# A new order of TensorE, ScalarE and VectorE work in the attention loop of an attention and mixture-of-experts kernel

## What was changed

Each engine's pass is put in another order, and some steps move to another pass.

- PE: `project`, `logits(g-1)`, `scores(g+2)`, `turn_h(g)`, `positions(g-1)`, `places(g-2)`; before it was `scores(g+2)`, `logits(g-1)`, `places(g-3)`, `project`, `turn_h(g)`, `positions(g-1)`. The projection is for `g` and not `g+1`.
- ACT: `normalize(g)` comes ahead of `x_sum(g+3)`; `project_out` ahead of `expert_weights`.
- DVE: `both(g+3)` is made two passes earlier, into the same two buffers; the expert weights of a row (`row_weights`) leave `route` and are made a pass later, their steps between others; `scaled_scores(g+1)` is ahead of `minus_mean(g+2)`; `x_variance` is ahead of the compares; `row_max` is split, with `minus_mean1` between its parts.
- `positions` waits for the read of `ps_p` (`pos_used`) and not for the end of the routing; `store_h` runs a tile later.

```diff
 # sync engine
-                if g >= 2:
-                    store_h(g - 2)
+                if g >= 3:
+                    store_h(g - 3)
 # TensorE
                 if g:
-                    pe.wait_ge(routed, g)
+                    pe.wait_ge(pos_used, g)
-            for g in range(N + 3):
+            for g in range(N + 2):
+                if g + TB < N:
+                    project(g // TB + 1, g % TB)
+                if 1 <= g <= N:
+                    logits(g - 1)
                 if g + 2 < N:
                     scores(g + 2)
-                if 1 <= g <= N:
-                    logits(g - 1)
-                if g >= 3:
-                    places(g - 3)
-                for c in ((0, 1) if g == 0 else (g + 1,)):
-                    if c + TB < N:
-                        project(c // TB + 1, c % TB)
                 if g < N:
                     turn_h(g)
                 if 1 <= g <= N:
                     positions(g - 1)
+                if 2 <= g < N + 2:
+                    places(g - 2)
 # ScalarE
                 if g < N:
                     x1_square(g)
+                if g + TB < N:
+                    project_out(g // TB + 1, g % TB)
                 if g >= 2:
                     expert_weights(g - 2)
-                for c in ((0, 1) if g == 0 else (g + 1,)):
-                    if c + TB < N:
-                        project_out(c // TB + 1, c % TB)
+                if g < N:
+                    normalize(g)
                 if g + 3 < N:
                     x_sum(g + 3)
-                if g < N:
-                    normalize(g)
 # VectorE, helpers
+            def row_weights(g):
+
+                u = g % 2
                 v.wait_ge(ew_done, g + 1)
-                chain.link(v.reciprocal(r8[:, 0:1], e8sum[u][:]))
-                chain.link(v.tensor_tensor(r8[:, 1:2], r8[:, 0:1], tanh_g[:, 1:2], ALU.mult))
+                t = chain.mark(v.reciprocal(r8[:, 0:1], e8sum[u][:]))
+                yield
+                chain.wait(t)
+                t = chain.mark(v.tensor_tensor(r8[:, 1:2], r8[:, 0:1], tanh_g[:, 1:2], ALU.mult))
+                yield
+                chain.wait(t)
 # VectorE, the new loop
+            for g in range(N + 3):
                 u, f = g % 2, g % 4
                 c = sc[u]
-                places = route(g - 2) if g >= 2 else iter(())
-
+                places = route(g - 2) if 2 <= g < N + 2 else iter(())
+                weighted = row_weights(g - 3) if g >= 3 else iter(())
+                picked = choose(g - 1) if 1 <= g <= N else iter(())
+                highest = row_max(g + 1) if g + 1 < N else iter(())
+
+                if g + 1 < N:
+                    scaled_scores(g + 1)
                 if g + 2 < N:
                     minus_mean(g + 2)
...
                 next(places, None)
+                next(weighted, None)
                 next(places, None)
-                next(places, None)
-                if g + 1 < N:
-                    both_at = both(g + 1)
-                next(places, None)
+                next(weighted, None)
                 if g + 2 < N:
                     chain.mark(x_variance(g + 2))
-                x1_variance(g).then_inc(var_ready, 1)
-                for _ in places:
-                    pass
-                if g + 1 < N:
-                    row_max(g + 1, both_at)
-                minus_mean1(g)
-                if g >= 1:
-                    for _ in choose(g - 1):
-                        pass
+                next(places, None)
+                next(weighted, None)
+                next(places, None)
+                if g < N:
+                    x1_variance(g).then_inc(var_ready, 1)
+                next(highest, None)
+                if g < N:
+                    minus_mean1(g)
+                next(highest, None)
+                next(places, None)
+                next(picked, None)
+                if g + 3 < N:
+                    both(g + 3)
+                for _ in picked:
                     pass
```

More of the change, by code:

```diff
@@ L210, in flamingo_moe @@
         x1_squared = sem("x1_squared")
+        both_made = sem("both_made")
         nbias_ready = sem("nbias_ready")
@@ L226, in flamingo_moe @@
         h_stored = [sem(f"h_stored{i}") for i in range(4)]
+        pos_used = sem("pos_used")
         spots_ready = sem("spots_ready")
@@ L347, in _ @@
                     load_kpm(b + 1)
-            for g in (N - 2, N - 1):
+            for g in range(N - 3, N):
                 store_h(g)
@@ L581, in expert_weights @@
                     s.wait_ge(ew_done, g)
+                if g >= 2:
+                    s.wait_ge(routed, g - 1)
                 s.activation(e8[:], top[u][:], ACT.Exp, bias=ntop[u][:], accum_out=e8sum[u][:])
@@ L744, in both @@
             def both(g):
+                if g % TB == 0 and g:
+                    key_mask(g // TB)
                 v.wait_ge(kpm_used, g // TB + 1)
-                return chain.mark(v.tensor_tensor(both_add[:, g % 2], mask_add[:, g % TB], kpm_add[:], ALU.add))
+                v.tensor_tensor(both_add[:, g % 2], mask_add[:, g % TB], kpm_add[:], ALU.add).then_inc(both_made, 1)
             def minus_mean1(g):
@@ L755, in minus_mean1, with row_max @@
                                 ).then_inc(nbias_ready, 1)
-            def row_max(g, both_at):
+            def row_max(g):
                 u = g % 2
@@ L761, in row_max @@
                 v.wait_ge(scores_used, g + 1)
-                chain.wait(both_at)
+                v.wait_ge(both_made, g + 1)
                 t = chain.mark(v.tensor_tensor_reduce(zb[u][:], zb[u][:], both_add[:, u], 1.0, -3.0e38, ALU.add,
                                                       ALU.max, c[:, 3:4]))
+                yield
                 v.wait_ge(norm_ready, g + 1)
@@ L773, in route @@
                 v.wait_ge(pos_done, g + 1)
-                t = chain.mark(v.scalar_tensor_tensor(q_[:], sel[u][:], -BIG, ps_p[:], ALU.mult, ALU.add))
+                v.scalar_tensor_tensor(q_[:], sel[u][:], -BIG, ps_p[:], ALU.mult, ALU.add).then_inc(pos_used, 1)
                 yield
-                chain.wait(t)
+                v.wait_ge(pos_used, g + 1)
                 t = chain.mark(v.scalar_tensor_tensor(key[:], q_[:], -float(E), expert_no[:], ALU.mult, ALU.subtract))
@@ L845, in _ @@
             scaled_scores(0)
-            row_max(0, both(0))
-            for g in range(N):
+            both(0)
+            both(1)
+            for _ in row_max(0):
+                pass
+            both(2)
+            for g in range(N + 3):
                 u, f = g % 2, g % 4
                 c = sc[u]
-                places = route(g - 2) if g >= 2 else iter(())
+                places = route(g - 2) if 2 <= g < N + 2 else iter(())
[4 more added lines that the diff above has]
+                    scaled_scores(g + 1)
@@ L852, in _ @@
                 if g + 2 < N:
                     minus_mean(g + 2)
-                if g + 1 < N:
-                    if (g + 1) % TB == 0:
-                        key_mask((g + 1) // TB)
-                    scaled_scores(g + 1)
                 next(places, None)
-                v.wait_ge(exp_done, g + 1)
-                t = chain.mark(v.reciprocal(c[:, 4:5], psum_p[:, u:u + 1]))
+                if g < N:
+                    v.wait_ge(exp_done, g + 1)
+                    t = chain.mark(v.reciprocal(c[:, 4:5], psum_p[:, u:u + 1]))
@@ L861, in _ @@
                 next(places, None)
-                chain.wait(t)
-                t = chain.mark(v.tensor_tensor(c[:, 5:6], c[:, 4:5], tanh_g[:, 0:1], ALU.mult))
+                if g < N:
+                    chain.wait(t)
+                    t = chain.mark(v.tensor_tensor(c[:, 5:6], c[:, 4:5], tanh_g[:, 0:1], ALU.mult))
                 next(places, None)
-                chain.wait(t)
-                v.wait_ge(x_squared, g + 1)
-                v.scalar_tensor_tensor(xb[f][:], zb[u][:], c[:, 5:6], xb[f][:], ALU.mult, ALU.add).then_inc(x1_ready, 1)
+                if g < N:
+                    chain.wait(t)
+                    v.wait_ge(x_squared, g + 1)
+                    v.scalar_tensor_tensor(xb[f][:], zb[u][:], c[:, 5:6], xb[f][:], ALU.mult, ALU.add).then_inc(x1_ready, 1)
@@ L881, in _ @@
-                minus_mean1(g)
-                if g >= 1:
-                    for _ in choose(g - 1):
-                        pass
-            for steps in (route(N - 2), choose(N - 1), route(N - 1)):
-                for _ in steps:
+                next(places, None)
+                next(weighted, None)
+                next(places, None)
+                if g < N:
+                    x1_variance(g).then_inc(var_ready, 1)
+                next(highest, None)
+                if g < N:
+                    minus_mean1(g)
```

## What the kernel has to compute

```python
# B=4, S=1024, H=1024, context width D=256, E=64 experts, I=384, top 8, CAP=256 tokens per expert
def attention(c, xn):                          # c: context, xn: layernorm(x)
    scores = (c @ Wq.T + bq) @ (c @ Wk.T + bk).T * 256 ** -0.5
    scores = scores * xn                       # elementwise, S x S
    scores = where(mask | key_padding_mask, -inf, scores)
    return softmax(scores)
x = x + tanh(g_xattn) * attention(ctx_512, layernorm(x))
h = layernorm(x)
probs = softmax(h @ gate_w.T);  w, sel = top_k(probs, 8);  w = w / sum(w)
pos = place of each (token, expert) in the expert's queue;  only pos < CAP is kept
x = x + tanh(g_ffn) * sum over kept experts of w * (silu(h @ wg) * (h @ wu)) @ wd
```

## The kernel as it stood

| what | value |
|---|---|
| median of 3 runs | 2001.27 us (1998.32 to 2002.17) |
| the profiled execution's own time | 2001.4 us |
| its span | 1999.7 us |
| PE busy | 1843.7 us (92%) |
| DVE busy | 1533.0 us (77%) |
| ACT busy | 1226.1 us (61%) |
| POOL busy | 1063.4 us (53%) |
| PE busy in slices 1 to 10 of 40 | 60 to 79%, second stage 90% or more |
| chain that ended last | PE 76%, issue 19%, POOL 2%, DVE 2%, ACT 1% |

### Profiler output for the unedited kernel

The page is one execution under the profiler, slowest core; times in us unless marked ns, Lnnn a source line. Parts: engine busy times, 40 slices in busy tenths (PEclk is TensorE's granted clock), DMA queues, the critical chain, the costliest instruction groups (busy, mean ns, idle before and its releaser), DMA issues.

```text
span 1999.7 us, 37501 instructions
## 1 busy us (share of the span) xinstructions
PE 1843.7 (92%) x12993; PEld 1334.9 (67%) x12993; DVE 1533.0 (77%) x2977; ACT 1226.1 (61%) x1795; POOL 1063.4 (53%) x817
## 2 busy tenths in 40 slices
PE   6777777764999999999999999999999999999997
PEld 2444444553777777777777777777777777777775
DVE  3787888986777777777777777777777777777773
ACT  4665666644666666666666666666666666666662
POOL 1000000006666666777666766766666766666661
PEclk9988888766999999999999999999999999999999
DMA  5336533324999999999999999999999999999993
GB/s 205 124 144 235 197 133 137 148 98 149 294 309 290 292 295 305 309 308 308 304 289 291 295 308 310 308 306 301 291 290 299 308 309 308 308 295 293 290 302 60
DMA packets 90075, 516.99 MB, mean 259 GB/s; under 512 B 16816, under 2 KB 19376, under 8 KB 64944
## 3 DMA queue, kind: packets, MB, share of 16 engines
q1 hardware_dynamic: 46304, 357.59, 45.2%
q0 software_dynamic: 43008, 151.04, 32.6%
q10 hardware_dynamic: 720, 7.86, 1.0%
HBM read 409.21 MB, written 107.22 MB: 258 GB/s over the span
## 4 chain that ended last, share of the span: by engine, by line
PE 76%; issue 19%; POOL 2%; DVE 2%; ACT 1%; DMA 0%; POOLq 0%; SPq 0%; DVEq 0%; ACTq 0%
PE ps_gu L471 50%; PE ps_d L480 25%; POOL norm L1013 1%; POOL xg L1042 1%; PE ps_t L379 0%; PE ps_j L379 0%; DMA b_qk<-in_bqT 0%; PE ps_s L390 0%; DVE at L797 0%; DVE at L796 0%; PE ps_t L400 0%; ACT junk L541 0%; ACT junk L534 0%; DVE split_d L916 0%; DVE piece_table L897 0%
## 5 line engine op out<-in xcount | busy, mean ns | idle before, releaser
L1042 POOL DMA_INDIRECT xg<-h_rows,g_idx x512 | 727.9, 1422 | 190.9 <-issue 135.3
L471 PE MATMUL ps_gu<-xT,split_g 128*128 128x256 bf16 x4608 | 535.7, 273 | 23.9 <-DVE xT L937 23.9
L471 PE MATMUL ps_gu<-xT,split_u 128*128 128x256 bf16 x4608 | 534.4, 273 | 0.0
L480 PE MATMUL ps_d<-split_d,act 128*128 128x512 bf16 x2304 | 510.6, 380 | 3.5 <-DVE act L926 3.5
L471 PEld LDWEIGHTS ps_gu<-xT,split_g 128*128 128x128 bf16 x4608 | 451.4, 98 | 90.4 <-issue 24.1
L471 PEld LDWEIGHTS ps_gu<-xT,split_u 128*128 128x128 bf16 x4608 | 450.9, 98 | 52.2
L480 PEld LDWEIGHTS ps_d<-split_d,act 128*128 128x128 bf16 x2304 | 226.0, 98 | 264.2 <-issue 7.7
L671 ACT ACTIVATE ob<-ps_d,wcol 128x512 f32<-128x512 f32 x256 | 171.4, 687 | 348.0 <-PE ps_d L480 348.0
L1062 POOL DMA_INDIRECT out<-ob,s_idx x128 | 205.0, 1602 | 302.4 <-ACT ob L671 220.5
L932 DVE STREAM_TRANSPOSE xt<-xg 128x512 f32<-128x512 f32 x256 | 166.5, 689 | 159.8 <-DMA xg<-h_rows,g_idx 159.8
L916 DVE TENSOR_TENSOR split_d<-raw_d,split_d 128x1536 bf16<-128x1536 f32 x128 | 219.3, 1755 | 79.7 <-ACT split_d L648 79.7
(11 more groups left out here) (96 smaller groups left out, 1504.7 us busy)
## 6 DMA issues: line engine op xcount, KB each, us to landing
raw_d<-in_wd SPq DMA_DIRECT2D x63, 1536.0 KB
raw_g<-in_wg SPq DMA_DIRECT2D x62, 1536.0 KB
raw_u<-in_wu SPq DMA_DIRECT2D x62, 1536.0 KB
h_rows<-hrow SPq DMA_DIRECT2D x34, 640.0 KB, 2.9
xb<-in_x SPq DMA_DIRECT2D x32, 512.0 KB, 3.3
out<-xb SPq DMA_DIRECT2D x32, 512.0 KB, 2.6
xg<-h_rows,g_idx POOLq DMA_INDIRECT x512
ctx_sb<-in_ctxT SPq DMA_DIRECT2D x4, 1024.0 KB, 6.1
```

What stands on the lines that cost most here:

```text
L471: mm = pe.matmul(ps_gu[m][:, t, :], w[:, wi, k, m * P:(m + 1) * P], xT[u][:, k, xi, :], start=(k == 0 and (wi, xi) == (0, 0)), stop=(k == ...
L480: mm = pe.matmul(ps_d[n][:], act[u][:, ai, m, half * P:(half + 1) * P], split_d[:, wi, m, c * NH:(c + 1) * NH], start=(m == 0 and (wi, ai) ...
L1042: p.indirect_dma_start(out=xg[u][:, g, :], out_offset=None, in_=h_rows, in_offset=bass.IndirectOffsetOnAxis(ap=g_idx[u][:, g:g + 1].bitcas ...
```

## Forecast, written ahead of the run

The prediction took DVE to bound attention: 1.5 us a tile of waits removed less 0.4 us of new waits gives 1.1 us, over 31 tiles 34 us, so 2001 - 34 = 1967 us, range 1950 to 1984 us.

## Measured

The kernel now needs 2.4% less time.

The changed kernel takes 1951.8 us (median of 4 runs, 1951.33 to 1953.54), the kernel before beside it 2000.26 us: a ratio of 0.9759, 95% interval 0.9742 to 0.9776, 48 us less. The forecast was 1967 us. The profiled execution took 1953.54 us, its span is 1951.8 us.

A forecast was written before the change was run, and what follows sets the result against it.

The forecast's parts named there:

- 34 us: Whole attention stage: forecast gain of 1.1 us a tile over 31 tiles, taking 2001 to 1967 us.
- VectorE bounds the attention stage: Attention stage: DVE is the bound, busy 90.25 of 100 us, against PE 77.84 and ACT 62.70.
- The gain reached the end whole: End of attention: experts start when attention is done, so the 34 us gain passes to the kernel's end.
- VectorE idled 1.5 us a tile for positions and for the sum of x: Attention, 100 to 400 us: DVE idles 20.7 us for positions and 15.5 us for the sum, over 24 tiles.
- Both waits come from ACT's order: ACT in attention: normalization stands behind the sum of x; normalizing first moves turn and positions up at least 1.04 us.
- the second wait: DVE's wait for the sum of x: no longer behind a late projection, which takes 0.6 us a tile.
- I leave about 0.4 us a tile to new waits.: Attention: earlier logits on PE and the exponential behind normalization and sum cost about 0.4 us a tile.
- Spreading the steps of the row weights removes a little more: DVE in attention: spreading these steps saves a little more, with no size given.
- no work added or removed on DVE: DVE in attention: the change neither adds nor removes work there.
- The way to a slower kernel, TensorE's clock falling to 0.63: PE in attention: 12.8 us a tile at clock 0.63 makes PE the bound, 2011 us; chance of slower 0.04.

## Looking back

### Why the prediction was right on the outcome, and which of its steps failed

The main cause of the measured gain is TensorE's new order, which makes the context projection the first work of a pass, so that ScalarE no longer stands before its copy of it. With TensorE's order put back the kernel is 27 us slower (ratio 0.9892 against 0.9759), and moving the projection to the front as the only edit of the kernel before saves 23 us (ratio 0.9883). The second cause is that VectorE's short dependent steps were mixed with independent ones: with them in a row again the kernel is 16 us slower (0.9839). With both put back it takes 1989.73 us, 39 of the 48 us.

The forecast had the direction and the bounding engine right, and the wrong cause. That its 34 us came near the 48 us is in part luck: it left new waits 0.5 us a tile too small, and VectorE's own time, which it left out, fell by 0.8 us a tile.

**VectorE bounds the attention stage.** This held. VectorE was busy 85% of the time in 24 passes of the middle, and its passes set the time: 12.65 us a tile before, 11.13 us after, 47 us over 31 tiles against 48 us measured. The gain reached the end whole, as forecast: the token table is 48.2 us earlier.

**VectorE idled 1.5 us a tile for positions and for the sum of x, and the change takes that away.** This held in size: 36.2 us in 24 tiles became 0.3 us in 25.

**"Both waits come from ACT's order", the normalization behind the sum of x.** This failed. With the sum put ahead of the normalization again, the changed kernel takes 1945.38 us (0.9735), not slower but if anything 5 us faster. The forecast had the normalization, and with it the turn and the positions, move up by the 1.04 us of the sum. But ScalarE waits before the normalization for GpSimd's result, 90.3 us in 25 passes of the changed kernel, and the sum put back fits into that wait, which becomes 62.5 us: the normalization begins 7.20 us behind the update of x in the median pass with either order, and the next exponential comes 1.04 us sooner. What held ScalarE before was the late projection: it idled 87.4 us from 100 to 380 us ahead of the copy. The prediction did say that the copy would no longer hold ScalarE, but put this down to the earlier chunk and gave it 0.6 us of the second wait. With the earlier chunk kept and only TensorE's order put back, ScalarE idles 85.9 us again. The trace could have told: the last eight passes of the kernel before, which have no projection, took 11.1 to 12.0 us, the others 12.0 to 13.4 us but for one of 16.2 us, with the same order of normalization and sum.

**"I leave about 0.4 us a tile to new waits."** Mis-sized: the new waits are 0.9 us a tile, 14.2 us for GpSimd and 7.6 us for the exponential in 25 tiles. The exponential's 0.3 us a tile was foreseen, GpSimd's was not. GpSimd's power of -0.5 took 0.69 us where it began 0.5 us ahead of the row maximum, as in nearly all passes before the change. It takes 1.60 us where it begins 0.18 us behind it, as after the change, and VectorE waits 0.57 us for it. With the choice of the top 8 moved between the two, the step takes 0.69 us again and the kernel 16 us less (0.9679). The Trainium skill, page "SBUF — State Buffer", section "Who interferes with whom", says that a VectorE instruction with two inputs in SBUF contends with a GpSimd instruction that reads SBUF, and that the order of issue decides which of them is blocked. The trace agrees for a GpSimd step that comes second: it should have ended at 309.35 + 0.69 = 310.04 us and ended at 310.95 us, behind the end of the row maximum at 310.40 us, whose two inputs lie in SBUF. In the other order no cost to the row maximum shows in its record: it takes 1.22 us where a GpSimd step began first.

**"Spreading the steps of the row weights removes a little more", with "no work added or removed on DVE".** The sum set this term to nothing. The instructions are indeed as many (1108 in 24 passes), but in these passes they are busy 13.2 us less, with 6.3 us less in short gaps, 0.8 us a tile together. The run with the steps in a row gives back 13.7 of these 19.5 us. It costs 16 us in all, 0.45 us on the usual pass (11.65 against 11.20 us); it put back the routing steps and the choice of the top 8 as well as the row weights, so no run gives the row weights alone. Idle time listed by the releaser does not show it, since dependent steps mostly lengthen the busy time: independent ones overlap in their records.

**The way to a slower kernel, TensorE's clock falling to 0.63.** It did not come: the granted clock between 100 and 380 us was 0.88 in the mean before and 0.93 after, while TensorE was busy 214 and 217 of the 280 us.

Not settled: which of the moves left brings the last 9 us. They are the row weights a pass later, the mask sum two passes earlier, the score product ahead of the step that waits for the sum, the normalization's bias between the parts of the row maximum, the wait on the positions' bank and ScalarE's order; 6 of the 9 us lie in the first two passes. Nor was normalization ahead of the sum tried in the kernel before, where the late projection leaves ScalarE less slack. With the projection moved there, ScalarE idled 73.0 us in 22 passes between the sum and the normalization, so that the sum was not what it waited for.

### What to carry to other kernels

When an engine that is not the bottleneck waits long for one product and a bottleneck step stands behind it in its program order, look first at where the producer makes that product: here one projection moved to the front of TensorE's pass was worth 23 us, and the reorder of two steps on the waiting engine nothing. Before giving a reorder of two steps the credit for a wait, compare passes of the same kernel that lack the suspected third step. On a bottleneck engine read the start-to-start times of short dependent steps as well as the listed waits. Let a GpSimd step that VectorE waits for begin ahead of a long VectorE instruction with two SBUF inputs, or beside short steps, and not just behind the start of the long one.

### What was not expected of the hardware

- A short VectorE step that needs the one before it starts 0.19 to 0.21 us behind it, an independent one 0.06 to 0.09 us, with recorded durations of 0.15 to 0.18 us in either case. Mixing eight such steps took them from 1.01 to 0.56 us.
- A GpSimd step on 128 x 2 numbers goes from 0.69 to 1.60 us when it begins 0.18 us behind a VectorE instruction of 1.23 us with two SBUF inputs. When it begins 0.5 us ahead of it, it stays at 0.69 us.
- ScalarE waited so long for GpSimd's result (90.3 us in 25 passes) that a sum of 1.04 us ahead of the normalization cost nothing: put back there, the kernel was 5 us faster by the medians, with intervals that overlap a little.
